# One turned maximum for both parities, with the operations that move with it, and the router's bias joined in PSUM

### Which function is being tuned?

```python
def _bi_wkv(r, k, v, w, u, time_emb):          # nf, df forward sums; nb, db backward sums
    num = nf + nb - ekv + euk * vf
    den = df + db - ek + euk
    base = sigmoid(r) * (num / maximum(den, 1e-08))
    return base * (0.8 + 0.2 * tf)

def _L0_attn_ref(x, Wq, Wk, Wv, Wo):            # 16 heads of 16 channels, 256 tokens
    att = einsum('bhtd,bhsd->bhts', q, k) / sqrt(hd) + mask
    z = einsum('bhts,bhsd->bhtd', softmax(att, axis=-1), v)
    return z.transpose(0, 2, 1, 3).reshape(B, T, D) @ Wo.T

def _L0_ffn_ref(x, ...):                        # 8 experts, 2 of them chosen per batch element
    logits = x0 @ switch_w.T + switch_b
    gate, top_idx = top_k(softmax(logits), TOPK)
    h = gelu(einsum('bhsd,bkfd->bkhsf', xh, w1[top_idx]) + b1[top_idx])
    o = einsum('bkhsf,bkdf->bkhsd', h, w2[top_idx]) + b2[top_idx]
    return (x + sum_k(o * gate)) @ w3.T + b3

x = x + _L0_attn_ref(_L0_cond_ref(...)); x = x + _L0_ffn_ref(_L0_cond2_ref(...)); ...
```

### What was edited?

The maxima of even and odd heads go into one 128-column tile, so that one turn serves both parities; two operations with a parity mask add it to the queries. The groups of heads are reordered, the last exponentials are split by channel block and not by head pair, and the turn of a block waits for its two copies only. One maximum with 1e-8 moves from GpSimd to two ScalarE operations (a Relu with bias -1e-8, then the addition of 1e-8). Two forward scans move on VectorE, one of them into the router, and the scale numbers leave the router for the score stage. The router's bias is added by TensorE, and maximum, index and comparison take PSUM and the unsigned index as they are. Two of TensorE's number products and one residual product move.

```diff
-GROUPS = [(0, 0), (1, 0), (0, 1), (1, 1)]
+GROUPS = [(0, 0), (0, 1), (1, 0), (1, 1)]
...
-        mx = sb("row_max", [P, TB, NB, 272])
+        mx = sb("row_max", [P, TB, NB, P])
...
         def wide_max(kb, rp):
-            places = mx[:, 1, kb, MAX_AT:MAX_AT + 256].rearrange("p (e g c) -> p g e c", e=2, g=RG)
-            return places[:, 2 * rp:2 * rp + 2, :, 0]
+            places = mx[:, 1, kb].rearrange("p (g e c) -> p g e c", g=RG, e=2)
+            return places[:, 2 * rp:2 * rp + 2, ::-1, 0]
...
# GpSimd
-            link(G.tensor_tensor(f[:, 1], f[:, 1], eu[:, 1, 1], ALU.add))
-            G.tensor_scalar(f[:, 1], f[:, 1], 1e-8, None, ALU.max).then_inc(s["den_max1"], 1)
+            G.tensor_tensor(f[:, 1], f[:, 1], eu[:, 1, 1], ALU.add).then_inc(s["den_sum1"], 1)
...
             G.tensor_tensor(eu[:, 1, 0], eu[:, 1, 0], f[:, 0], ALU.add).then_inc(s["num_sum1"], 1)
+            pool.wait_ge(s["euk"], 3)
+            G.tensor_tensor(eu[:, 2, 0], eu[:, 2, 1], fk[:], ALU.mult).then_inc(s["eukv"], 1)
...
# ScalarE
+            act.wait_ge(s["den_sum1"], 1)
+            link(A.activation(fwds[1][:, 1], fwds[1][:, 1], ACT.Relu, bias=const("drop")))
+            A.activation(fwds[1][:, 1], fwds[1][:, 1], ACT.Identity, bias=const("least")).then_inc(s["den_max1"], 1)
             act.wait_ge(s["vaug_ones"], 1)
+            values(0)
             act.wait_ge(s["den_max1"], 1)
-            reciprocal(rec[:, 1], fwds[1][:, 1])
-            values(0)
+            link(A.activation(rec[:, 1], fwds[1][:, 1], ACT.Ln))
             values(1)
+            A.activation(rec[:, 1], rec[:, 1], ACT.Exp, scale=-1.0).then_inc(s["rec"], 1)
             exponentials(0)
             exponentials(1)
-            exponentials(2)
+            act.wait_ge(s["st_full"], len(ST_UNITS))
+            for kb in range(NB):
+                A.activation(probs[:, 4 + kb].rearrange("p r (b n) -> p (r b) n", b=2),
+                             bank[1][:].rearrange("p (g n) -> p g n", g=RG)[:, :, T * kb:T * kb + T],
+                             ACT.Exp, scale=D0 ** -0.5).then_inc(s["probs"], 1)
...
# TensorE
-                for e in range(2):
-                    for t in range(TB):
-                        last = nc.tensor.transpose(bk(TURN_BANK[kb])[:, e * T + t * P:e * T + (t + 1) * P],
-                                                   mx[:, t, kb, 144 * e:144 * e + P], ident)
+                for t in range(TB):
+                    last = nc.tensor.transpose(bk(TURN_BANK[kb])[:, t * P:(t + 1) * P], mx[:, t, kb], ident)
...
             def turn(kb):
-                pe.wait_ge(s[("zaug", "zaug_odd")[kb]], 2)
+                pe.wait_ge(s["zaug"], kb + 1)
+                pe.wait_ge(s["zaug_odd"], kb + 1)
...
-            for n in range(len(GROUPS)):
-                pe.wait_ge(s["probs"], 3 + n // 2)
-                weighted_wide(n)
-            for rp in range(2):
-                pe.wait_ge(s["probs"], 5 + rp)
-                for kb in range(NB):
-                    weighted_narrow(GROUPS.index((kb, rp)))
+            pe.wait_ge(s["probs"], 3)
+            weighted_wide(0)
+            weighted_wide(1)
+            pe.wait_ge(s["probs"], 4)
+            weighted_wide(2)
+            pe.wait_ge(s["probs"], 5)
+            weighted_narrow(0)
+            weighted_narrow(1)
+            weighted_wide(3)
+            pe.wait_ge(s["probs"], 6)
+            weighted_narrow(2)
+            weighted_narrow(3)
             turn(0)
             turn(1)
-            for o in range(NB):
-                mm(bk(SUM_BANK[o])[:, 0:T], ident, x[:, o], start=True, stop=False)
+            mm(bk(SUM_BANK[0])[:, 0:T], ident, x[:, 0], start=True, stop=False)
             turn_back(0)
+            mm(bk(SUM_BANK[1])[:, 0:T], ident, x[:, 1], start=True, stop=False)
             turn_back(1)
...
+            pe.wait_ge(s["in_small"], 16)
+            mm(bk(1)[:, 0:E], ident, col(SWB_COL, E), start=True, stop=False)
             pe.wait_ge(s["probs"], 6)
             pe.wait_ge(s["eukv"], 2)
             second_num(0, 0)
             pe.wait_ge(s["num_scans2"], 1)
+            pe.wait_ge(s["lgr"], 1)
+            mm(bk(1)[:, 0:E], const("ones"), lgr[:], start=False, stop=True).then_inc(s["logit_full"], 1)
             second_num(0, 1)
-            pe.wait_ge(s["lgr"], 1)
-            mm(bk(1)[:, 0:E], const("ones"), lgr[:], start=True, stop=True).then_inc(s["logit_full"], 1)
             second_num(0, 2).then_inc(s["num_sum2"], 1)
             second_num(1, 0)
-            second_num(1, 1)
...
-            second_num(1, 2).then_inc(s["num_sum2"], 1)
+            second_num(1, 1)
...
+            second_num(1, 2).then_inc(s["num_sum2"], 1)
             third_residual(0)
...
# VectorE
-                V.tensor_tensor(qe[:, :, kb], qe[:, :, kb], bk(TURN_BANK[kb]).rearrange("p (e t) -> p e t", e=2),
-                                ALU.add).then_inc(s["max_in"], 1)
+                for e in range(2):
+                    last = V.scalar_tensor_tensor(qe[:, e, kb], bk(TURN_BANK[kb])[:, 0:T], col(PARITY_COL + 1 - e),
+                                                  qe[:, e, kb], ALU.mult, ALU.add)
+                last.then_inc(s["max_in"], 1)
...
             take(1)
-            scan(2, 1, False, 0)
             dve.wait_ge(s["in_offset"], 16)
             own = dve.value_load(offset[0:1, 0:1], min_val=0, max_val=OWN)
+            V.tensor_scalar(gam2, col(GAMMA_COL, NB), -0.5, None, ALU.mult)
+            dve.wait_ge(s["in_iscale"], 16)
+            link(V.tensor_copy(iscale, iscale_bf[:]))
+            link(V.reciprocal(rscale, iscale))
+            V.tensor_scalar(rscale, rscale, gain, None, ALU.mult)
+            V.tensor_scalar(oscale, iscale, col(WS_COL), None, ALU.mult)
             max_into_q(1)
-            scan(2, 1, False, 1)
+            scans(2, 1, False)
...
             dve.wait_ge(s["own_padded"], 1)
-            scan(3, 0, False, 0)
             for n in (1, 3):
                 dve.wait_ge(s["av_full"], n + 1)
...
             V.reduce_sum(lgr[:], lmask[:], axis=X).then_inc(s["lgr"], 1)
-            V.tensor_scalar(gam2, col(GAMMA_COL, NB), -0.5, None, ALU.mult)
...
-            V.tensor_scalar(oscale, iscale, col(WS_COL), None, ALU.mult)
+            scan(3, 0, False, 0)
             dve.wait_ge(s["logit_full"], 1)
-            ins = V.tensor_tensor(logit[:], bk(1)[:, 0:E], col(SWB_COL, E), ALU.add)
...
-            link(V.max(top[:], logit[:]))
+            link(V.max(top[:], bk(1)[:, 0:E]))
             V.tensor_scalar(below[:], top[:], top[:, 0:1], None, ALU.subtract).then_inc(s["below"], 1)
-            link(V.max_index(topi[:], top[:], logit[:]))
-            link(V.tensor_copy(topf[:], topi[:]))
+            link(V.max_index(topi[:], top[:], bk(1)[:, 0:E]))
             dve.wait_ge(s["in_expert"], 16)
-            V.scalar_tensor_tensor(hot[:], inner(topf[:, 0:TOPK], EB), const("iota"), outer(expert[:], TOPK),
+            V.scalar_tensor_tensor(hot[:], inner(topi[:, 0:TOPK], EB), const("iota"), outer(expert[:], TOPK),
                                    ALU.is_equal, ALU.mult).then_inc(s["hot"], 1)
```

More of the change, by code:

```diff
@@ L72 @@
 CONSTS = {"ident": P, "mean8": P, "centre": P, "ones": P, "negd": P, "negi": P, "smask": P, "diagm": 32,
-          "bdm": 8, "place": P, "iota": 1, "negj": 1, "eps": 1}
+          "bdm": 8, "place": P, "iota": 1, "negj": 1, "eps": 1, "least": 1, "drop": 1}
 CONST_AT = dict(zip(CONSTS, np.cumsum([0] + list(CONSTS.values())).tolist()))
@@ L86 @@
 V_BANK = [5, 6]
-MAX_AT = 16
 VAR_BANK = [4, 5]
@@ L160, in build @@
         lgr = sb("lgr", [P, E])
-        logit = sb("logit", [P, E])
         top = sb("top", [P, 8])
         topi = sb("topi", [P, 8], U32)
-        topf = sb("topf", [P, 8])
         below = sb("below", [P, 8])
@@ L240, in build @@
         masked = probs[:, 0:4]
-        bank = [ctx.enter_context(nc.psum_tensor(f"bank{i}", [P, 1024], F32)) for i in range(0, 8, 2)]
+        bank = [ctx.enter_context(nc.psum_tensor(f"bank{i}", [P, 2048], F32)) for i in range(0, 8, 4)]
         def bk(i):
-            return bank[i // 2][:, 512 * (i % 2):512 * (i % 2) + 512]
+            return bank[i // 4][:, 512 * (i % 4):512 * (i % 4) + 512]
         def pair(i):
-            return bank[i // 2]
+            return bank[i // 4][:, 512 * (i % 4):512 * (i % 4) + 1024]
         def mat(name):
@@ L262, in wide_max @@
         def wide_max(kb, rp):
-            places = mx[:, 1, kb, MAX_AT:MAX_AT + 256].rearrange("p (e g c) -> p g e c", e=2, g=RG)
-            return places[:, 2 * rp:2 * rp + 2, :, 0]
+            places = mx[:, 1, kb].rearrange("p (g e c) -> p g e c", g=RG, e=2)
+            return places[:, 2 * rp:2 * rp + 2, ::-1, 0]
         def narrow_max(rp):
-            places = mx[:, 0, :, MAX_AT:MAX_AT + 256].rearrange("p k (e g c) -> p g k e c", e=2, g=RG)
-            return places[:, 2 * rp:2 * rp + 2, :, :, 0]
+            places = mx[:, 0].rearrange("p k (g e c) -> p g k e c", g=RG, e=2)
```

(31 more changed lines are left out.)

### Where does the old version spend its time?

How to read it: one execution, slowest core, us unless ns; L and a number is a source line. 1 busy time by engine, 2 the same in 40 slices (tenths; PEclk the granted TensorE clock), 3 DMA queues, 4 the chain that set the end, 5 groups by cost and what they waited for, 6 DMA issues and landing times.

```text
span 75.8 us, 1856 instructions; the slowest of 8 cores (75.3 to 75.8 us)
## 1 busy us (share of the span) xinstructions
PE 64.5 (85%) x715; PEld 45.1 (60%) x715; DVE 63.5 (84%) x156; ACT 47.2 (62%) x101; POOL 24.1 (32%) x36
## 2 busy tenths in 40 slices
PE   4996878998899997998999998999799999878030
PEld 1325534885478685566778574445796888767010
DVE  0089999899999999996796997997898989866880
ACT  3267379039998627898499957754662079569200
POOL 7330000700599960009910000560000951390000
PEclk9999999999999999999999999999999999999965
DMA  0948999999896100000296968881000000000002
GB/s 3 205 23 274 366 276 353 335 303 349 260 325 197 25 4 9 0 0 9 36 129 98 164 116 176 162 205 29 0 0 0 0 9 0 0 0 0 4 0 69
DMA packets 4586, 8.55 MB, mean 113 GB/s; under 512 B 834, under 2 KB 3682, under 8 KB 4322
## 3 DMA queue, kind: packets, MB, share of 16 engines
q1 hardware_dynamic: 4000, 8.23, 41.8%
q10 hardware_dynamic: 578, 0.21, 1.5%
HBM read 8.29 MB, written 0.16 MB: 112 GB/s over the span
## 4 chain that ended last, share of the span: by engine, by line
PE 46%; DVE 27%; ACT 13%; issue 5%; DMA 4%; DVEq 1%
PE bank L593 7%; PE bank L584 5%; DMA lead<-in_lead 4%; PE bank L853 4%; ACT L404 3%; PE bank L631 3%; DVE fwd_even L989 3%; PE bank L882 3%; PE bank L864 3%; PE bank L706 3%; PE bank L662 2%; DVE fwd_odd L989 2%; PE bank L847 2%; DVE bwd_even L987 2%; ACT q_heads L453 2%
## 5 line engine op out<-in xcount | busy, mean ns | idle before, releaser
L404 ACT ACT_TABLE_LOAD x6 | 7.7, 1283 | 1.3 <-PEq L1396 1.2
L460 ACT ACTIVATE probs<-bank 128x1024 f32<-128x1024 f32 x6 | 5.8, 1023 | 2.5 <-PE bank L593 2.3
L601 PE MATMUL bank<-still 128*128 128x512 bf16 x15 | 5.1, 505 | 1.1 <-POOL still L328 1.1
L584 PE MATMUL bank<-consts_bf 128*128 128x256 bf16 (+1 forms) x24 | 5.2, 311 | 0.9 <-ACT k_heads L453 0.5
L987 DVE TENSOR_TENSOR_SCAN bwd_odd<-seq,numbers 128x255 f32<-128x255 f32 (+1 forms) x8 | 5.9, 755 | 0.0
L989 DVE TENSOR_TENSOR_SCAN fwd_even<-numbers,seq 128x256 f32<-128x256 f32 x8 | 5.8, 737 | 0.0
L1259 DVE TENSOR_TENSOR probs<-bank,wmask 128x1024 f32<-128x1024 f32 x4 | 4.8, 1221 | 0.6 <-PE bank L882 0.6
L987 DVE TENSOR_TENSOR_SCAN bwd_even<-seq,numbers 128x255 f32<-128x255 f32 x8 | 5.2, 668 | 0.0
L989 DVE TENSOR_TENSOR_SCAN fwd_odd<-numbers,seq 128x256 f32<-128x256 f32 (+1 forms) x8 | 5.1, 673 | 0.0
L1070 DVE TENSOR_REDUCE row_max<-bank 128x4 f32<-128x1024 f32 x4 | 4.8, 1220 | 0.0
L371 POOL TENSOR_TENSOR eu<-fwd_even,rec 128x512 f32<-128x512 f32 x1 | 1.3, 1272 | 10.1 <-DVE b2s L1193 10.1
(11 more groups left out here) (246 smaller groups left out, 181.2 us busy)
## 6 DMA issues: line engine op xcount, KB each, us to landing
switch<-in_switch SPq DMA_DIRECT2D x1, 2048.0 KB, 14.0
wmask<-decay_rows SPq DMA_DIRECT2D x1, 2048.0 KB, 16.7
weights<-in_weights SPq DMA_DIRECT2D x1, 1280.0 KB, 17.5
weights<-in_weights SPq DMA_DIRECT2D x1, 768.0 KB, 5.6
weights<-in_weights SPq DMA_DIRECT2D x1, 512.0 KB, 8.1
consts<-in_consts SPq DMA_DIRECT2D x1, 469.5 KB, 6.7
fk<-in_fside SPq DMA_DIRECT2D x1, 256.0 KB, 3.1
x<-in_x SPq DMA_DIRECT2D x1, 256.0 KB, 3.8
```

What stands on the lines that cost most here:

```text
L404: A.add_instruction(mybir.InstLoadActFuncSet(name=nc.get_next_instruction_name(), act_func_set_id=which))
L460: A.activation(probs[:, 2 * u + rp], pair(base + 2 * rp)[:].rearrange("p (b n) -> p b n", b=2), ACT.Exp, scale=D0 ** -0.5).then_inc(s["pro ...
L584: mm(four(base + g, n)[:, :, masked_at[kind]], identb, (later if masked_at is LATER else later_turned).unsqueeze(1).to_broadcast([P, 512 / ...
L601: mm(bk(at), still[:, 0:P], still[:], start=True, stop=True)
```

### How long did it take before?

| what | value |
|---|---|
| time, median of 3 runs (lowest, highest) | 77.55 us (77.45, 77.55) |
| time of the profiled execution | 77.55 us |
| its span from first to last instruction, slowest core | 75.8 us (cores: 75.3 to 75.8) |
| TensorE matmul busy | 64.5 us (85%) |
| VectorE busy | 63.5 us (84%) |
| ScalarE busy | 47.2 us (62%) |
| GpSimd busy | 24.1 us (32%) |
| chain that ended last, shares of the span | PE 46%, DVE 27%, ACT 13%, issue 5%, DMA 4% |
| granted TensorE clock, mean of the two dies | 0.985 and 0.984 |

### Faster or slower?

Change in run time: +2.6%.

The changed kernel took 79.55, 79.53, 82.1 and 82.02 us (median 80.78) against 77.55 us (77.45 to 77.62) before: slower. The comparison leaves disturbed executions out, here the two of 82 us, and gives a ratio of 1.026 (95% interval 1.023 to 1.028).

What follows compares the result with a forecast made beforehand. The prediction took the kernel as bound by an alternation of TensorE, ScalarE and VectorE with almost no slack. Its terms, 0.15 + 0.55 + 0.3 - 0.15 = 0.85 us gained, gave 76.7 us, range 76.1 to 77.3 us.

Steps and rivals of the forecast that it cites:

- The rest shifts along unchanged; the router's shift should hold to the end.: Behind the router: everything moves earlier unchanged, so the summed gain of 0.85 us should last to the kernel's end.
- Score stage: Turned maximum: second transposes from 0.60 to about 0.3 us, VectorE's add about 0.05 us longer; 0.15 us gained.
- Attention's tail: Turn skips ScalarE's 0.39 us copy, one residual product fewer precedes the first turn back; 0.5 to 0.6 us gained.
- Router: Logit add (0.15 us) and cast (0.17 us) leave the chain; with their waits 0.3 us gained.
- Given back: Three TensorE number products end behind the hot mask, one moves behind the expert product; 0.15 to 0.2 us lost.
- Sum: Whole kernel: 0.15 + 0.55 + 0.3 - 0.15 = 0.85 us faster.
- The worst case named: Ahead of the second maximum: input scale landing 2.5 us later stalls VectorE about 1.3 us, giving 78.0 us.

### Why was the prediction wrong?

The forecast was 76.7 us (76.1 to 77.3), 0.85 us faster; measured were 79.5 us and more. **The main cause of the loss is TensorE's instruction fetch.** In the kernel before, its third block of instructions (16 KB) comes at 35.4 to 36.0 us on all cores. In the changed kernel it comes at 47.4 to 47.9 us on 3 of 8 cores, while the decay mask's 2 MB are in flight; TensorE runs dry at 48.6 to 48.8 us, stands 0.9 to 1.45 us in the expert product (the matrix product behind the router) and goes on 1.3 us behind the end of the packet. The slowest span grows from 75.8 to 76.9 us, and what lies outside it from 1.75 to 2.65 us, where those three cores fetch once more behind their last instruction: 1.1 + 0.9 = 2.0 us, which is the difference of the profiled executions. With 32 TensorE instructions added at the start, and nothing removed, no core of the profile stopped there and the time was 78.37 us (80.78 us without them); with the mask's transfer cut to an eighth (which makes the output another one) no core stopped either, and it was 77.66 us.

The step that failed is "The rest shifts along unchanged; the router's shift should hold to the end." The gain of 0.5 us did reach the third layer's gate on the cores that didn't stop, but on three cores TensorE stood still behind the router, and the slowest of them lost 1.85 us. The forecast counted semaphores, engines and landings of data; the queue that brings TensorE's own instructions was on none of these lists.

Point by point, on a core that doesn't stop:

- Score stage (half of the maxima's transposes leave, the add to the queries becomes two masked operations), 0.15 us expected: 0.02 us came. The transposes went from 0.60 to 0.38 us, not to 0.3, so the add started 0.2 us earlier; but in two operations it took 0.89 us and not 0.75, which used that up. Each of the two takes 0.48 us, as an operation of this kind and size from a bank did already in the kernel before (the first gate); 0.32 to 0.41 us was too small. VectorE's scale operations ahead of the add cost nothing: with them moved behind the router it started at the same place.
- Attention's tail (a turn that waits for one copy less, and one residual product less ahead of the first turn back), 0.5 to 0.6 us expected: the first copy came 0.57 us earlier as said, but the second half waits for its own normalization and the one residual product of 0.43 us ahead of its turn back, so the second layer's gate came 0.38 us earlier, the 0.02 us of the score stage included.
- Router (logit add and cast leave the chain), 0.3 us expected: 0.48 us between that gate and the hot mask, which marks the chosen experts. From the router's fold to the hot mask 1.91 us became 1.45.
- Given back (three number products of TensorE just behind the hot mask, one more behind the expert product), 0.15 to 0.2 us expected: 0.32 us from hot mask to expert sum (4.00 us before, 4.32 us after). The mask's product queues behind three number products, and VectorE waits 0.21 us for the last number product behind the expert product, as the forecast described; the size was too small.
- Sum, 0.85 us expected: 0.5 to 0.6 us. The direction of all four terms was right; each was off by 0.1 to 0.2 us: score stage and tail gained less, the router gained more, and more was given back.
- The worst case named, an input scale that lands late for VectorE, does happen: waits of 0.39 to 1.68 us on 4 of 8 cores with the 32 instructions, and in the kernel before the scale had landed at up to 28.4 us on some cores, which the one core looked at (26.2 us) did not show. But it isn't the cause: with the scale operations moved behind the router alone the kernel still took 80.25 us, and in the changed kernel's own profile no core waited more than 0.1 us.

What is left without both pauses is seen with 32 instructions more and the scale operations moved behind the router: spans of 75.0 to 75.6 us, yet 78.09 us, still 0.55% slower than before, as 2.5 to 2.7 us lie outside the span. This rest is the fetch behind the last instruction: in the nine profiles that have one, the time is the end of its latest packet less 0.24 or 0.25 us, and what lies outside the span is 2.0 to 3.0 us; in the two that have none it is 1.75 and 1.8 us. An estimate from these numbers: with no pause, no late scale and no such fetch, the slowest spans of this last kernel (75.4 to 75.6 us) plus 1.8 us would give 77.2 to 77.4 us, against 77.55 us before. The shortest execution of all runs, with an eighth of the mask, took 77.27 us.

The two executions of 82 us were not profiled. A likely reason, seen in the profiles of the kernels with 8 more instructions and with a later mask: behind six pauses of 1.7 to 2.3 us the granted clock fell to 0.50 for 3.4 us, and in the one followed through a pause of 1.74 us cost 3.7 us.

Open stays why the third packet is late. The trace shows packets and not requests. Queueing behind other packets is not the whole of it: with an eighth of the mask one core's queues were empty for 2.5 us before the packet started at 41.6 us. Eight instructions more at the start, the wait of 0.55 us put back at the first turn, and a mask issued 1.2 us later were each tried, and none brought the fetch back to 35 to 36 us on every core; 32 more instructions did so as measured from TensorE's own progress: in both kernels that have them the packet starts within 0.8 us of TensorE's instruction record 699 (counted in order of time) on all eight cores, against 0.5 to 1.0 us behind it in the kernel before. Why 32 do what 8 don't is not shown either.

### What carries over to other kernels?

A kernel whose busiest engine runs 1,465 recorded instructions, as here, has a hidden input, its instruction fetch. One packet of it moved by 12 us on three cores after a change that was aimed elsewhere and left the large transfer beside it as it was. So look at the packets of kind "instruction" on every core, before and after a change, and above all at a pause called "issue" in the middle of like instructions; and where the time grows by more than the slowest span, look for such a packet behind the last instruction. A span that is the slowest of eight cores has to be read on all eight: both the late blocks and the late landings of the scale (25.5 to 28.4 us before) showed only there. And a small operation that waits for a DMA at the tail of a long queue is placed where its latest landing, not its typical one, is past.

### What did the runs show of the hardware?

- TensorE ran dry at the same record (955) on all 19 cores that stopped, in six kernels, whatever was moved around it; with 8 instructions put in at the start it stopped four products earlier in the program. It went on 1.1 to 1.6 us behind the end of the late packet on all 19. Adding 32 harmless instructions made a kernel faster (80.78 to 78.37 us).
- A kernel's time can end with an instruction packet that comes behind its last instruction: in nine profiles of nine the time was the end of the latest such packet less 0.24 or 0.25 us, 0.2 to 1.2 us more than the slowest span plus 1.8 us.
- A large transfer can slow a fetch. On the cores of the changed kernel that didn't stop, with the mask's 2 MB in flight, the fourth packet started 0.7 to 2.7 us behind record 955 and took up to 2.9 us; with an eighth of the mask it started 0.5 to 0.7 us behind and took 0.9 to 1.4 us. The Trainium skill (DMA: Bandwidth & Descriptors, Queues, rings and completion order) says that each DMA engine takes turns between its queues packet by packet; by that, a request made at 36 us would not wait until 47 us. No run shows the request's moment, so whether this holds for the third packet is open; with an eighth of the mask it came at 37.6 to 41.8 us, on one core after 2.5 us in which its queues were empty.
- TensorE stood still for 1.7 to 2.3 us on ten cores. On six of them 3.4 us at granted clock 0.50 followed; on the other four, one of them after 2.25 us, the clock stayed at 1.00.
